# Attention rows by VectorE block turns and a DRAM round trip, one pipeline step deeper, with a new TensorE order

**Profiler page.** The page is one execution under the profiler, slowest core; times in us unless marked ns, Lnnn a source line. Parts: engine busy times, 40 slices in busy tenths (PEclk is TensorE's granted clock), DMA queues, the critical chain, the costliest instruction groups (busy, mean ns, idle before and its releaser), DMA issues.

```text
span 2703.5 us, 62887 instructions
## 1 busy us (share of the span) xinstructions
PE 2573.6 (95%) x19072; PEld 2495.7 (92%) x19072; DVE 2403.2 (89%) x5876; ACT 1507.9 (56%) x3982; POOL 1452.4 (54%) x1045
## 2 busy tenths in 40 slices
PE   3999999999999999999999999999999999999996
PEld 3899999999999999999999999999999999999985
DVE  7789989989998998998998998998998999899885
ACT  2455555555555555555555555555555555555553
POOL 5455555555555555555555555555555555555542
PEclk8999999999999999999999999999999999999997
DMA  4011111111111111111111111111111111111100
GB/s 155 31 39 38 50 39 38 46 43 38 43 45 38 39 49 38 39 49 38 38 50 38 38 50 38 38 50 38 38 49 39 38 44 44 38 43 46 38 31 20
DMA packets 76975, 117.57 MB, mean 43 GB/s; under 512 B 8465, under 2 KB 24849, under 8 KB 76945
## 3 DMA queue, kind: packets, MB, share of 16 engines
q1 hardware_dynamic: 76944, 117.21, 13.0%
HBM read 83.62 MB, written 33.55 MB: 43 GB/s over the span
## 4 chain that ended last, share of the span: by engine, by line
PE 56%; DVE 22%; issue 18%; POOL 2%; DVEq 1%; ACT 1%; DMA 0%; POOLq 0%; SPq 0%
PE pair L289 27%; PE wide L289 13%; DVE h L722 5%; DVE ln L736 4%; PE heads L426 3%; DVE ht_lo L799 3%; PE heads L402 2%; PE score L359 2%; PE score L384 2%; PE wide L443 2%; DVE z L677 2%; PE pair L426 2%; DVE nmax L687 1%; DVE ln L742 1%; PE heads L407 1%
## 5 line engine op out<-in xcount | busy, mean ns | idle before, releaser
L961 POOL TENSOR_TENSOR xl_lo<-xl,xl_hi 128x1024 fp32r<-128x1024 f32 x128 | 420.7, 3286 | 608.9 <-ACT xl_hi L564 608.9
L289 PE MATMUL pair<-w_hi,ht_hi 128*128 128x258 f32 x2048 | 445.7, 299 | 48.2 <-DVE ht_lo L799 40.4
L289 PE MATMUL pair<-w_hi,ht_lo 128*128 128x258 f32 x2048 | 413.5, 283 | 0.0
L289 PE MATMUL pair<-w_lo,ht_hi 128*128 128x258 f32 x2048 | 413.0, 283 | 0.0
L973 POOL TENSOR_TENSOR wh_lo<-wh,wh_hi 128x516 fp32r<-128x516 f32 x128 | 166.5, 1301 | 450.9 <-ACT wh_hi L511 450.9
L289 PEld LDWEIGHTS pair<-w_hi,ht_hi 128*128 128x128 f32 x2048 | 324.0, 190 | 90.4 <-issue 79.4
L289 PE MATMUL wide<-w_hi,xt_hi 128*128 128x344 f32 x1536 | 350.2, 337 | 27.4 <-ACT w_hi L490 27.4
L693 DVE SCALAR_TENSOR_TENSOR e<-z 128x128 f32<-128x128 f32 (+1 forms) x384 | 371.0, 966 | 4.5
L289 PE MATMUL wide<-w_hi,xt_lo 128*128 128x344 f32 x1536 | 327.0, 321 | 0.0
L289 PE MATMUL wide<-w_lo,xt_hi 128*128 128x344 f32 x1536 | 325.5, 320 | 0.0
L289 PEld LDWEIGHTS pair<-w_lo,ht_hi 128*128 128x128 f32 x2048 | 318.8, 190 | 0.0
(11 more groups left out here) (123 smaller groups left out, 6695.8 us busy)
## 6 DMA issues: line engine op xcount, KB each, us to landing
xt<-in_x_t SPq DMA_DIRECT2D x128, 256.0 KB, 2.7
x_in<-in_x SPq DMA_DIRECT2D x128, 256.0 KB, 2.6
out<-res SPq DMA_DIRECT2D x128, 256.0 KB, 2.1
adj<-in_adj_t SPq DMA_DIRECT2D x128, 64.0 KB, 1.7
w_raw<-in_w SPq DMA_DIRECT2D x9, 512.0 KB, 3.7
h<-in_a_src SPq DMA_DIRECT2D x1, 512.0 KB, 4.6
ex<-in_a_dst SPq DMA_DIRECT2D x1, 512.0 KB, 6.4
xl<-in_w SPq DMA_DIRECT2D x1, 512.0 KB, 8.9
```

The lines of the kernel that those rows point to most:

```text
L289: mm = pe.matmul(d, lhs[a], rhs[b](ch), start=(k == 0 and n == 0), stop=(k == kts - 1 and n == 2), skip_group_check=True)
L961: pool.tensor_tensor(xl_lo[:, :], xl[:, 0:HF], xl_hi[:, :], ALU.subtract).then_inc(xl_lo_s, 1)
```

**Starting point.**

| what | before |
|---|---|
| time, median of three runs | 2705.66 us (2705.0 to 2705.94) |
| span of the profiled execution | 2703.5 us |
| TensorE matmul busy | 2573.6 us (95%), 19072 instructions |
| VectorE busy | 2403.2 us (89%) |
| ScalarE busy | 1507.9 us (56%) |
| GpSimd busy | 1452.4 us (54%) |
| mean granted TensorE clock | 0.989 of full speed |
| chain that ended last | TensorE 56%, VectorE 22%, issue 18% |

**Computes.**

```python
xl = (x @ W).reshape(B, N, H, F)
asrc = einsum('bnhf,hf->bnh', xl, a_src); adst = einsum('bnhf,hf->bnh', xl, a_dst)
e = leaky_relu(asrc[:, :, None, :] + adst[:, None, :, :], 0.2)
attn = softmax(where(mask[..., None], e, NEG_INF), axis=1)
out = einsum('bsdh,bshf->bdhf', attn, xl)
...
x = layernorm(x + gat2(elu(gat1(x))))      # layer 0, mask = (adj > 0) | eye
x = layernorm(x + leaky(gat3(x)))          # layer 1, mask = adj > 0
```

**Modification.** The transposes that spread the attention columns leave TensorE. VectorE turns the last 32 columns of the product in 32x32 blocks, SyncE writes the wanted rows to DRAM and reads them back broadcast to all partitions, GpSimd adds the mask, and ScalarE does the leaky function with the destination value as its bias. The masks, the residual of layer 1 and the score sums are on GpSimd; the low parts of x2 and wh come straight from PSUM on VectorE instead of from a copy on GpSimd. `av1` follows one step later, `xw3` is that of graph i-3 and `av3` that of graph i-4, `av2` goes to the bank `score` and `av3` to `pair`. The mask of graph g is made into a ring of four. All steps are written out, without a loop.

```diff
         def run(eng, step):
-            for i in range(LOOP_FROM):
-                step(i, i % 2)
-            with eng.Fori(LOOP_FROM, LOOP_TO, 2) as i:
-                step(i, 0)
-                step(i + 1, 1)
-            for i in range(LOOP_TO, STEPS):
-                step(i, i % 2)
+            for i in range(STEPS):
+                step(i, i % RING)
...
+            def columns2(g, r):
+                    wait(sp, col2_s, g)
+                    wait_dma(sp, rows2_in, g - 2, c)
+                    sp.dma_start(att2_d[c].rearrange("(b j) -> b j", b=4),
+                                 att2t[28::32, :]).then_inc(col2_out[c], 16)
+            def back2(g, r):
+                    wait_dma(sp, col2_out, g, c)
+                    wait(sp, z2_s, g - 1)
+                    sp.dma_start(rows2[:, :], rows(att2_d[c], N)).then_inc(rows2_in[c], 16)
...
 TensorE
-                xw1(i, c, [0])
-                bcast3(i - 3)
-                xw1(i, c, [1])
-                ht(i - 1)
-                xw1(i, c, [2, 3])
-                hw2(i - 1, [0])
-                bcast1(i)
-                hw2(i - 1, [1, 2, 3, 4])
-                x1t(i - 2, c)
-                hw2(i - 1, [5])
-                av3(i - 3)
-                hw2(i - 1, [6, 7])
-                xw3(i - 2, [0])
-                bcast2(i - 1)
-                xw3(i - 2, [1])
-                pt1(i)
-                xw3(i - 2, [2, 3])
-                pt2(i - 1)
-                av1(i)
-                av2(i - 1)
+                xw1(i, r, [0])
+                x1t(i - 3, r - 3)
+                xw1(i, r, [1, 2, 3])
+                pt1(i - 1)
+                av3(i - 4)
+                av1(i - 1)
+                xw3(i - 3, [0, 1, 2])
+                ht(i - 1, 0)
+                xw3(i - 3, [3])
+                pt2(i - 2)
+                ht(i - 1, 1)
+                hw2(i - 1, [0, 1])
+                av2(i - 2)
+                hw2(i - 1, [2, 3, 4, 5, 6, 7])
...
 ScalarE
+                    for k in range(H):
+                        last = act.activation(e1[:, k, :], z1[:, k, :], ACT.Prelu, bias=att1[:, H + k:H + k + 1],
+                                              alpha=SLOPE)
...
 VectorE
+            def att_xl(g, r):
+                    dve.tensor_copy(att1[:, :], wide[:, 2, S1:S1 + 2 * H]).then_inc(att1_s, 1)
+                    wait_dma(dve, col1_out, g - 1, r - 1, H)
+                    dve.transpose(att1t[:, :], wide[:, 2, S1 + 2 * H - 32:S1 + 2 * H]).then_inc(col1_s, 1)
...
+                att_h(i - 2, r - 2)
+                x2_rest(i - 2)
+                x1_rest(i - 3)
+                negative_max(i - 2, e2[:, :], nmax2[:, :], e2_s, nmax2_s, p2_s, 1)
+                att_xl(i, r)
+                bias_xl(i)
+                p1_rest(i - 1)
+                denominator(i - 2, den2, rden2, p2_s, 1, y2_s, rden2_s)
                 elu(i - 1, 0)
                 elu(i - 1, 1)
+                statistics(i - 4, ln3, y3, y3_s, bn3_s, mv3_s)
+                att_wh(i - 3, r - 3)
+                ht_rest(i - 1, 0)
+                newton(i - 4, ln3, guess3_s, step3_s, factor3_s, rstd3_s)
+                normalise3(i - 4, r - 4)
+                wh_rest(i - 3)
+                ht_rest(i - 1, 1)
+                p2_rest(i - 2)
+                negative_max(i, e1[:, :, :], nmax1[:, :], e1_s, nmax1_s, p1_s, H)
+                residual2(i - 2, r - 2)
...
 GpSimd
+                scores2(i - 2, r - 2)
+                residual3(i - 4, r - 4)
+                xl_rest(i)
+                scores1(i, r)
+                xt_rest(i + 1, r + 1)
+                residual_bias(i - 1, r - 1)
+                scores3(i - 3, r - 3)
+                normalise_p1(i)
+                make_masks(i + 1, r + 1)
```

More of the change, by code:

```diff
@@ L240, in load_x, with load_adj, store_res @@
                     sp.dma_start(x_in[:, c, :], x[g]).then_inc(x_in_s[c], 16)
-            def load_adj(g, c):
+            def load_adj(g, r):
+                c = r % 2
                 if live(g):
-                    wait(sp, mask_t_s, g - 2)
                     wait(sp, mask1_s, g - 2)
                     sp.dma_start(adj[:, c, :], adj_t[g]).then_inc(adj_in[c], 16)
[L248 to L254, removed]
+            def store_res(g, r):
+                c = r % 2
                 if live(g):
@@ L257, in step, with columns1, back1 @@
                     sp.dma_start(out[g], res[:, c, :]).then_inc(res_out[c], 16)
+            def columns1(g, r):
+                c = r % 2
+                if live(g):
+                    wait(sp, col1_s, g)
+                    wait_dma(sp, rows1_in, g - 2, c)
+                    for h in range(H):
+                        sp.dma_start(att1_d[c, h].rearrange("(b j) -> b j", b=4),
+                                     att1t[24 + h::32, :]).then_inc(col1_out[c], 16)
+            def back1(g, r):
+                c = r % 2
+                if live(g):
+                    wait_dma(sp, col1_out, g, c, H)
+                    wait(sp, z1_s, g - 1)
+                    sp.dma_start(rows1[:, :, :].rearrange("p h n -> p (h n)"),
+                                 rows(att1_d[c].rearrange("h n -> (h n)"), H * N)).then_inc(rows1_in[c], 16)
@@ new lines, in columns3, with back3 @@
+            def columns3(g, r):
+                c = r % 2
+                if live(g):
+                    wait(sp, col3_s, g)
+                    wait_dma(sp, rows3_in, g - 2, c)
+                    sp.dma_start(att3_d[c].rearrange("(b j) -> b j", b=4),
+                                 att3t[28::32, :]).then_inc(col3_out[c], 16)
+            def back3(g, r):
+                c = r % 2
+                if live(g):
+                    wait_dma(sp, col3_out, g, c)
+                    wait(sp, z3_s, g - 1)
+                    sp.dma_start(rows3[:, :], rows(att3_d[c], N)).then_inc(rows3_in[c], 16)
@@ L260, in _, with step @@
+            def step(i, r):
+                columns2(i - 2, r - 2)
+                back2(i - 2, r - 2)
+                load_adj(i + 2, r + 2)
+                load_xt(i + 2, r + 2)
+                columns1(i, r)
+                back1(i, r)
+                load_x(i, r)
+                if is_step(i, 0):
+                    load_part(PARTS3[1])
+                columns3(i - 3, r - 3)
+                back3(i - 3, r - 3)
+                store_res(i - 4, r - 4)
             load_xt(0, 0)
@@ L270, in _ @@
             load_adj(0, 0)
+            load_adj(1, 1)
             load_xt(1, 1)
@@ L292, in split_matmul, with xw1 @@
                 return mm
-            def xw1(g, c, kts):
+            def xw1(g, r, kts):
+                c = r % 2
                 if not live(g):
@@ L302, in xw1 @@
                     wait(pe, xt_lo_s, g)
-                    wait(pe, wh_s, g - 3)
-                    wait(pe, p2_lo_s, g - 2)
+                    wait(pe, xl_s, g - 1)
+                    wait(pe, wh_lo_s, g - 4)
+                    wait(pe, p2_lo_s, g - 3)
                 for k in kts:
@@ L312, in xw1, with pt1, pt2, av1 @@
                     mm.then_inc(xw1_s, 1)
+            def pt1(g):
+                if live(g):
+                    wait(pe, p1_n_s, g)
+                    wait(pe, x1_lo_s, g - 2)
+                    for k in range(H):
+                        mm = pe.transpose(score[:, k * N:(k + 1) * N], p1_n[:, k, :], ident[:, :])
+                    mm.then_inc(pt1_s, 1)
+            def pt2(g):
+                if live(g):
+                    wait(pe, p2_s, g)
+                    if before_end(g + 2):
+                        wait(pe, xl_s, g + 2)
+                    pe.transpose(wide[:, 2, 0:N], p2[:, :], ident[:, :]).then_inc(pt2_s, 1)
+            def av1(g):
+                if live(g):
+                    wait(pe, p1_hi_s, g)
+                    wait(pe, xl_hi_s, g)
+                    wait(pe, xl_lo_s, g)
+                    for half in range(2):
+                        for k in (2 * half, 2 * half + 1):
+                            for n, v in enumerate((xl_hi, xl_lo)):
+                                pe.matmul(heads[:, half, (k % 2) * F:(k % 2 + 1) * F], p1_hi[:, k, :],
+                                          v[:, k * F:(k + 1) * F], start=(k % 2 == 0 and n == 0), stop=False,
+                                          skip_group_check=True)
+                        if half == 0:
+                            wait(pe, p1_lo_s, g)
+                        for k in (2 * half, 2 * half + 1):
+                            mm = pe.matmul(heads[:, half, (k % 2) * F:(k % 2 + 1) * F], p1_lo[:, k, :],
+                                           xl_hi[:, k * F:(k + 1) * F], start=False, stop=(k % 2 == 1),
+                                           skip_group_check=True)
+                        mm.then_inc(av1_s, 1)
+            def ht(g, half):
+                if live(g):
+                    wait(pe, h_s, g, 2, 1 - half)
+                    for k in range(4):
+                        f = half * 4 + k
```

(198 more changed lines are left out.)

444 lines of the change are left out of this document (133 added, 311 removed).

**Outcome.** Slower: a run takes 13.1% more time than it did.

The changed kernel takes 3062.41 us (median of four runs, 3053.22 to 3066.19) against 2705.33 us before: ratio 1.1315, 95% interval [1.1298, 1.1332]. It is 357 us slower.

The account below looks back on a forecast made before the run. TensorE was taken to bound the kernel before, at 20.4 us a step. Stalls of 2.85 us against 0.7 and 0.3 saved gave 1.85 us more in each of 128 steps, 235 us in all: 2940 us, range 2770 to 3080.

Parts of the forecast that it names:

- three places: Before `av1`, `hw2` and `av2`, where TensorE stands behind VectorE's fixed order each step; stalls of 2.85 us together.
- The first wait: Before `av1`: the low part of p1 comes 2.5 us after `xw1` ends, stalling TensorE about 0.85 us.
- the trip has slack: DRAM round trips lie in the deeper pipeline's slack; pass 2's, holding VectorE's maximum ahead of `xw1`'s end, has under 1 us.
- The second and third waits: Before `hw2`, for the low part of h's first half, about 0.8 us; before `av2`, for p2's low part, about 1.2.
- its own terms: Before `hw2`: 0.3, 0.35 and 0.68 us on VectorE against 0.6 us of `pt2` and half of `ht` on TensorE.
- copy and block turn: VectorE's work on `xl` after `xw1`, ahead of p1's low part; estimated at 0.35 us.
- the three Newton operations: Tiny VectorE operations ahead of the low part of p2, which `av2` needs; estimated at 0.5 us.
- The saving: Six transposes a step off TensorE save 0.7 us, as four cost 0.46 us; 0.3 more if the old wait vanished.
- the old wait: TensorE's wait for VectorE in the kernel before, 0.3 us a step.

**Why the prediction was right, and where its sum was short.**

**Main cause.** TensorE's new order makes it wait four times a step for high and low parts that VectorE and ScalarE, each in its fixed order, make late: by the waits that the profile names 3.0 us a step against 0.3 before, and with all gaps between matmuls counted from start to start 4.08 against 0.61. They are late for two reasons, and both had to be taken away at once. First, the attention row of pass 2 now goes through DRAM, 4.9 us, and VectorE and ScalarE wait for its scores ahead of work that TensorE needs sooner. Second, three low parts (of the attention weights of passes 1 and 2, and of the first half of h) stand behind other work on VectorE. With the row not waited for, and so left out of the scores, the kernel took 2884.95 us, with the low parts moved up (and two high parts ahead of them) 2943.3 us, with both 2716.3 us, against 3062.41 us for the changed kernel and 2705.33 us before: 346 of 357 us. The added transfers, the deeper pipeline and the written-out steps were all still there in that last kernel.

**Direction and mechanism: right.** The prediction said that TensorE, and not the amount of work on VectorE, is what counts, and that three places in the new order put it behind VectorE for longer than the saved transposes bring. VectorE's busy time did fall, from 2403.2 to 1804.3 us, and the time rose by 13%. The chance of 0.81 for slower was on the right side. The range held by little: 3062 us lies 18 us below its upper end of 3080 us.

**The first wait: the term that was mis-sized.** For `av1`, the attention product of pass 1, the prediction counted a stall of 0.85 us: VectorE would take up the result of `xw1` (x·W1) 0.3 us after its end and come to the low part of p1 from there. In the timeline `xw1` ended at 1516.35 us and VectorE took up its result at 1517.61 us, 1.26 us after, because that work stood behind the maximum of pass 2. The high part of p1 was late for the same reason, on ScalarE, where it stood behind the leaky function of pass 2; the sum did not have that at all. From the place where the next matmul could have started, the waits for the high and the low part were 0.56 and 1.16 us in that step, 1.72 in all: 0.87 us more than predicted, times 128 some 111 of the 122 us by which 2940 us was too low.

**The step behind it: the trip has slack.** The prediction gave the way of pass 2's attention row through DRAM just under 1 us to spare, and said that a slower one adds to the time. It had no row for a transfer that must land before the next may start, and the trip took 4.9 us. Transfers that the kernel had before also land later now: the adjacency of 64 KB in 3.1 us instead of 1.7. There was no slack but a deficit, and it was half of the loss: 177 us came back with the row not waited for.

**The second and third waits: about right.** For `hw2` (h·W2) the prediction said 0.8 us, where its own terms give 0.73; the profile names 0.51, and from the place of the next matmul it is 0.74 in the step shown. For `av2`, the attention product of pass 2, it said 1.2 us and the profile names 1.09, 1.14 from the place of the next matmul in the step shown. The latter carries only the name "issue". That it was p2, and nothing of TensorE's own, is shown by the run with the low parts moved up, in which the wait is gone. That run moved p2's high part too, but in the step shown the wait ended 0.1 us after the low part. Two of its estimates were off by themselves: copy and block turn took 0.20 us from start to start and not 0.35, the three Newton operations 0.80 and not 0.5.

**The saving: there, and taken back.** The prediction let six transposes bring 0.7 us a step and the old wait 0.3. Counted from start to start, the matmuls of a step did fall by 0.66 us, from 19.74 to 19.08, in the changed kernel and in all its variants. The gaps of the kernel before were 0.61 us and not 0.3, since the profile counts a wait from the modelled end of a matmul. In the best run, with both causes taken away, new gaps of 1.37 us a step took the saving back, and a step took 20.45 us against 20.36 before.

**Luck.** The changed kernel has 0.37 us a step of small gaps and slower matmuls beside the big waits, which the sum did not have; the old gaps were 0.31 us larger than it counted. That these two nearly cancel is luck: with the first alone the time would have come out some 40 us longer, beyond the range.

**The side not priced.** The prediction did not price the written-out steps. Alone they made the kernel before 175 us slower, which by its size could have been half of the loss. Putting a loop back into the changed kernel, with plain Relu for the leaky functions, gave 3079.82 us and the same four waits, so it was not.

**What to carry to other kernels.**

Before a value is taken off an engine and sent round through memory, ask what stands behind its consumer in the fixed order of each engine it comes back to: here 0.7 us a step was taken off the busiest engine and the step became 2.8 us longer, since VectorE and ScalarE queued urgent work behind a row in transit. Price every wait of the busiest engine by the full order of its supplier, and when two delays meet at one place, remove them together before judging either. A wait named "issue" can be a supplier that the profile did not match; move that supplier and see. And count waits from one matmul's start to the next: in the best run here the profile named 0.23 us a step, and there were 1.37.

**What the runs showed of the hardware.**

- A row of 0.5 KB written to DRAM from four partitions and read back to 128 partitions (64 KB) took 4.9 us in the mean of 128 steps, from the end of the block turn to GpSimd's start. The block turn of 128x32 values itself took 0.21 us. Four such writes in a row held SyncE's queue for 2.1 to 2.3 us.
- An operation of VectorE that starts just behind a long one of GpSimd can last until that one ends: 2.61 us instead of 0.54 for a scalar operation on 128x512 values in SBUF, and 2.30 instead of 0.34 us for one with two SBUF inputs of 128x128. A start 0.05 us ahead of GpSimd's spared the first one, and GpSimd's operation then took 3.35 instead of 2.36 us. The Trainium skill's page "SBUF — State Buffer", section "SBUF: two separate sides", says that the port pair of the two engines is an exclusive lock, held for the whole instruction by the one that starts first; the traces of these two cases agree, with these numbers. So a change that only shifts two engines against each other, as writing out the loop did here, can cost 1.4 us a step.
- TensorE's clock fell now and then in the changed kernel, here after two waits of 0.47 and 1.01 us in `av1`. The windows (PE busy, granted clock, DMA) of one place:

```profile
1537.00:1543.00 6.00, 4.52 (x28) 1.00 0.24 66
1543.00:1546.00 3.00, 3.00 (x19) 0.62 0.15 47
```

  After a stretch with waits at the full 2.4 GHz, most of 3 us were granted 1.2 GHz, and two matmuls of 258 columns took 0.43 us from start to start instead of 0.24. Over the whole run the mean was 0.983 against 0.989 before. That is 52 us of full clock missing instead of 30, so at most some 22 of the 357 us. With the low parts moved up alone, where single waits lasted up to 2.8 us, the mean was 0.970.
